# Plain fp32 matmuls, row sums by two additions, one ring and ten held units in a graph Laplacian kernel

## The chip, the cores and the metric

The kernel runs on one core of a Trainium2 chip. The metric is the device time of one execution in microseconds, lower is better; three runs of the kernel before took 3479.13, 3480.76 and 3481.41 us.

## The reference, cut to what matters

N is 8192 nodes, each with 128 features; `adj` is a dense 8192x8192 fp32 matrix (268 MB).

```python
h = relu(layernorm(x))
def lap_mul(A, x):
    d = 1 / sqrt(sum(A, axis=-1))
    return d[:, None] * (A @ (d[:, None] * x))
z  = leaky_relu(lap_mul(adj, h) @ W1 + b1, 0.1)
sq = sum(z * z, axis=-1)
d2 = maximum(sq[:, None] + sq[None, :] - 2 * (z @ z.T), 0)
S  = exp(-sqrt(d2 + 1e-10) / 2)          # only the 4 largest of each row are kept
out = x + lap_mul(S + adj, h) @ W2 + b2
```

So `adj` is summed by rows and multiplied with the scaled h, z.z^T gives the four nearest nodes of each row, and `adj` is multiplied a second time with h scaled by the new degrees, with four gathered neighbour rows added.

## The kernel before, in words

Rows of `adj` come in C = 16 row groups of W = 512 and columns in 64 tiles of 128. A unit (R, c) is row group R and four column tiles, 128x2048 fp32, 1 MB. All loads are issued by SyncE in a hand-written order, and every engine's list of instructions is written out by hand with semaphores between them.

**Stage A** (L345 to L361, L643 to L672, L775 to L834, L974 to L1017). Row group by row group all 16 units are loaded, in `ORDER[R]`: known columns (c < R-1, whose scaled h exists) mixed with columns still unknown, the unit (R, R-1) at place 7, and last the held ones c = R+2, R+1, R. VectorE reduces each unit over its four tiles to `part` (L787, one TENSOR_REDUCE of 128x2048); GpSimd adds the parts to `rsum` (L648); TensorE turns the sums with four small matmuls against ones (`turn_sums`, L999), VectorE and ScalarE take the reciprocal and root, GpSimd refines it (`newton`) and scales h (`scale_h`, L656). Between the sums VectorE also takes mean and variance of the group's h (`norm`, `norm_root`). A unit whose column is known is multiplied at once (L989, plain fp32 matmuls); a held one (R <= c <= R+HOLD, HOLD = 2) stays in one of 6 slots until its column's scale is known, and is then multiplied in a bank of its own and added by VectorE (`add_held`, L821). The other slots form a ring of NF = 8. At place 12 SyncE waits for the normalised h and stores it (L358 to L361), with the later loads queued behind.

**Stage B** (L363 to L372, L496 to L508, L681 to L687, L858 to L861, L1029 to L1045). The 91 units above the diagonal that could not be multiplied in A are loaded again, as pairs of tiles into a ring of 6. From here on the kernel multiplies split numbers: ScalarE rounds a pair to fp32r (`itemH`, L492), VectorE (in later stages also GpSimd, L700) subtracts to get the rest (`itemL`, L854), h is split likewise (`hsH`, `hsL`), and `multiply` runs three fp32r matmuls for each product of tiles:

```python
H, L = itemH[:, g % 2, e], itemL[:, g % 2, e]
pe.matmul(dst, lh[e], H, start=start and e == 0, stop=False)
pe.matmul(dst, lh[e], L, start=False, stop=False)
ins = pe.matmul(dst, ll[e], H, start=False, stop=stop and e == 1)
```

Interleaved with it, z is made for each row group as soon as its sum over the columns is whole (steps `Z_AT`: a matmul of the degrees, one with W1, bias, leaky relu, split to `zTH` and `zTL`, squares, and a matmul that collects the norms in `xrow`). After the last, a short chain makes the norms (L529 to L530, L883 to L889, L1072).

**Similarity** (L1075 to L1090, evictions L538, search L928 and L929). For each of 64 row tiles t, four batches n of four 128x512 outputs: a norm matmul each (L1082; K = 32, the four in different 32-row strips of the array), then three fp32r matmuls each. ScalarE copies the results to `v` (two tiles deep), VectorE takes the eight largest and their places. After every eighth tile come distances, root and exponential, new degrees, the scaled h of that block (`refine`), and its store to `hs_dram` for the gathers. From tile 16 on each batch is followed by one pair of the second product (`c_pair`), a unit of four pairs added to `acc` by VectorE (L899); 16 more units follow the last tile.

**Last stage** (L434 to L452, L607 to L615, L735 to L764, L962 to L970, L1132 to L1148). The remaining four of eight column blocks of the second product, 16 pairs for each row group; for each row tile four indirect gathers on GpSimd (L739), scaled by ScalarE (L594) and summed by VectorE (L954), added by a matmul with the identity (`add_nbrs`, L1118); then chunk add (L960), W2 (`times_w2`, L1128), scaling (L603), and on GpSimd b2 + x and the last add (L746, L752). SyncE loads row group R only after `o_made` says that the last add of R-2 is done (L438).

## Time and profile before

| what | value |
|---|---|
| median of three runs | 3480.76 us (3479.13 to 3481.41) |
| the profiled execution, its own time | 3485.67 us |
| its span | 3483.9 us |
| mean granted TensorE clock | 0.934 of 2.4 GHz |
| busy TensorE / VectorE / ScalarE / GpSimd | 2718.9 / 2902.9 / 1477.0 / 1489.3 us |
| bytes moved | 680 MB, 195 GB/s over the span |

Busy times of TensorE are sums of records that overlap, as each matmul is drained while the next one streams; starts of successive records say what one costs. A plain fp32 matmul leaves two records.

### The profile page before, as it was taken

Reading aid. Unit: us, or ns where it says so; the run is one execution under the profiler, and the core shown is the slowest. Engines: PE = TensorE matmul, PEld = TensorE weight load, DVE = VectorE, ACT = ScalarE, POOL = GpSimd, SP = SyncE. Lnnn points to the kernel's source line nnn. Section 1 sums busy time; section 2 is a strip of 40 time slices with the busy share of each in tenths; the row PEclk is TensorE's granted clock in tenths of the full one; section 3 lists DMA queues with packets and bytes.
Section 4 is the critical chain, followed back from the end, with each engine's and each line's share of the span. In section 5 each row is a group of like instructions: output and inputs, shape, how many; then the busy total and the mean of one; then the engine's idle time right before and its main releaser. Section 6 shows DMA issues by size and latency. Waiting matters only on the chain.

```text
span 3483.9 us, 28266 instructions
## 1 busy us (share of the span) xinstructions
PE 2718.9 (78%) x10064; PEld 1722.0 (49%) x10064; DVE 2902.9 (83%) x1357; ACT 1477.0 (42%) x1813; POOL 1489.3 (43%) x1068
## 2 busy tenths in 40 slices
PE   0345568789988777788799999999999657777776
PEld 0112223334445555555577767776776335555554
DVE  9999999999977666599989989998999346666665
ACT  0000000000026666544466656665665335656665
POOL 3333333333334444200145545454545225766664
PEclk9777788899999999999899999999999899999999
DMA  8576675766747777300034434333434567777766
GB/s 334 230 321 270 264 318 216 314 281 247 316 167 227 232 223 232 97 1 0 30 110 120 116 114 115 115 115 109 115 115 123 173 205 254 293 262 269 290 244 229
DMA packets 171673, 679.98 MB, mean 195 GB/s; under 512 B 20880, under 2 KB 36624, under 8 KB 138768
## 3 DMA queue, kind: packets, MB, share of 16 engines
q1 hardware_dynamic: 162768, 661.19, 53.7%
q0 software_dynamic: 8192, 16.79, 1.4%
q8 instruction: 82, 1.34, 0.2%
q14 instruction: 55, 0.45, 0.0%
q10 hardware_dynamic: 576, 0.20, 0.0%
HBM read 665.52 MB, written 12.58 MB: 195 GB/s over the span
## 4 chain that ended last, share of the span: by engine, by line
PE 37%; DVE 31%; issue 14%; ACT 8%; DMA 5%; POOL 3%; SPq 0%; ACTq 0%; DVEq 0%; POOLq 0%
DVE part L787 15%; ACT itemH L492 6%; PE zz L1086 6%; DVE itemL L854 6%; PE zz L1087 5%; PE zz L1088 5%; DVE I L929 4%; DVE top L928 4%; DMA cring<-adj_in 3%; PE pb L1024 3%; PE pb L1026 2%; PE pb L1025 2%; PE gb L1024 2%; PE zz L1082 2%; PE gb L1026 2%
## 5 line engine op out<-in xcount | busy, mean ns | idle before, releaser
L787 DVE TENSOR_REDUCE part<-unit 128x512 f32<-128x2048 f32 x240 | 867.4, 3674 | 0.0
L989 PE MATMUL gb<-unit,h_all 128*128 128x512 f32 x1088 | 539.2, 655 | 296.7 <-DMA unit<-adj_in 190.2
L538 ACT ACTIVATE v<-zz 128x1024 f32<-128x1024 f32 x512 | 524.4, 1027 | 504.1 <-PE zz L1088 451.5
L700 POOL TENSOR_TENSOR itemL<-cring,itemH 128x1024 fp32r<-128x1024 f32 x204 | 490.0, 2403 | 467.5 <-ACT itemH L492 467.5
L928 DVE MAX8 top<-v 128x8 f32<-128x8192 f32 x64 | 556.2, 8690 | 87.6 <-ACT v L538 87.6
L648 POOL TENSOR_TENSOR rsum<-rsum,part 128x512 f32<-128x512 f32 x240 | 304.7, 1269 | 632.5 <-DVE part L787 632.5
L929 DVE FIND_INDEX8 I<-top,v 128x8 uint32<-128x8192 f32 x64 | 555.9, 8685 | 0.0
L989 PEld LDWEIGHTS gb<-unit,h_all 128*128 128x128 f32 x1088 | 225.3, 211 | 596.5 <-issue 389.8
L854 DVE TENSOR_TENSOR itemL<-dring,itemH 128x1024 fp32r<-128x1024 f32 x256 | 322.2, 1259 | 194.4 <-ACT itemH L492 194.0
L1086 PE MATMUL zz<-zTH 128*128 128x512 f32 x1024 | 439.4, 429 | 0.0
L739 POOL DMA_INDIRECT nbr<-hs_dram,I x256 | 349.8, 1366 | 179.2 <-DVE nsum L954 90.4
L1087 PE MATMUL zz<-zTL,zTH 128*128 128x512 f32 x1024 | 408.8, 399 | 0.0
L1088 PE MATMUL zz<-zTH,zTL 128*128 128x512 f32 x1024 | 407.6, 398 | 0.0
L492 ACT ACTIVATE itemH<-dring 128x1024 fp32r<-128x1024 f32 x256 | 270.8, 1058 | 228.4 <-PE zz L1026 171.6
L854 DVE TENSOR_TENSOR itemL<-bring,itemH 128x1024 fp32r<-128x1024 f32 x182 | 239.6, 1328 | 142.2 <-ACT itemH L492 137.8
L1024 PE MATMUL zz<-itemH,late 128*128 128x512 f32 x512 | 222.6, 435 | 149.3 <-DVE itemL L854 138.3
L492 ACT ACTIVATE itemH<-cring 128x1024 fp32r<-128x1024 f32 x256 | 268.8, 1051 | 127.4 <-DMA cring<-adj_in 123.9
L1024 PE MATMUL pb<-itemH,hsH 128*128 128x512 f32 x512 | 223.7, 437 | 106.5 <-DVE itemL L854 61.0
L466 ACT ACTIVATE rt<-rt 128x4 f32<-128x4 f32 (+1 forms) x40 | 8.2, 206 | 639.6 <-DVE rt L795 509.5
L492 ACT ACTIVATE itemH<-bring 128x1024 fp32r<-128x1024 f32 x182 | 192.6, 1059 | 136.6 <-PE gb L1026 136.6
L1086 PEld LDWEIGHTS zz<-zTH 128*128 128x128 f32 x1024 | 196.9, 192 | 98.7 <-issue 64.3
L686 POOL TENSOR_TENSOR hsL<-h_all,hsH 128x512 fp32r<-128x512 f32 x91 | 151.9, 1669 | 193.6 <-ACT hsH L506 193.6
(115 smaller groups left out, 3849.7 us busy)
## 6 DMA issues: line engine op xcount, KB each, us to landing
unit<-adj_in SPq DMA_DIRECT2D x256, 1024.0 KB, 11.6
cring<-adj_in SPq DMA_DIRECT2D x256, 512.0 KB, 3.6
dring<-adj_in SPq DMA_DIRECT2D x256, 512.0 KB, 7.7
bring<-adj_in SPq DMA_DIRECT2D x182, 512.0 KB, 4.3
h_all<-x_in SPq DMA_DIRECT2D x16, 256.0 KB, 9.3
h_dram<-h_all SPq DMA_DIRECT2D x16, 256.0 KB, 2.2
hrow<-h_dram SPq DMA_DIRECT2D x8, 512.0 KB, 4.6
hs_dram<-hrow SPq DMA_DIRECT2D x8, 512.0 KB, 5.0
```

Source lines behind the costliest of these rows:

```text
L492: act.activation(itemH[:, g % 2], src, ACT.Copy).then_inc(h_ready, 1)
L538: act.activation(v[:, t % 2, p * 2 * W:(p + 1) * 2 * W], zz[(8 * t + p) % 3][:, :], ACT.Copy).then_inc(v_copied, 1)
L700: pool.tensor_tensor(itemL[:, g % 2], cring[:, q % 2], itemH[:, g % 2].bitcast(F32), ALU.subtract).then_inc(pool_l_ready, 1)
L787: dve.reduce_sum(dst, src.rearrange("p j w -> p w j"), AX_X).then_inc(summed, 1)
L854: dve.tensor_tensor(itemL[:, g % 2], src, itemH[:, g % 2].bitcast(F32), ALU.subtract).then_inc(l_ready, 1)
L928: step(dve.max(top8[:, j], v[:, t % 2]))
L929: dve.max_index(I8[:, t], top8[:, j], v[:, t % 2]).then_inc(top_found, 1)
L989: ins = pe.matmul(dst[:, :], h_all[:, c * JT + jt], src[:, jt], start=jt == 0 and (alone or (R, c) == FIRST_OF[R]), stop=jt == JT - 1 and ...
L1024: pe.matmul(dst, lh[e], H, start=start and e == 0, stop=False)
L1086: pe.matmul(dst[s], zTH[:, here], chunk(zTH, c), start=False, stop=False)
L1087: pe.matmul(dst[s], zTH[:, here], chunk(zTL, c), start=False, stop=False)
L1088: ins = pe.matmul(dst[s], zTL[:, here], chunk(zTH, c), start=False, stop=True)
```

## The change

It is a large edit of nearly every engine's list. All splitting goes: matmuls take fp32 operands as they are. The row sum of a unit is two additions on VectorE (`half`, then `part`). HOLD is 3, with ten held slots, and NF is 5; one ring of 1 MB units then serves A, B, the second product and the last stage. The norm matmuls of the similarity have full height (K = 128) and take a selecting matrix for each of the 16 chunks. B has 78 units. Products join the similarity from tile T0 = 24 on, one unit of four tiles behind each batch; their sums are copied by ScalarE and added by GpSimd. Two blocks (4 units a row group) are left for the last stage, where VectorE sums neighbours by two additions and adds b2 and x; GpSimd only gathers. The diff is cut to its core.

```diff
-NF = 8
-HOLD = 2
+NF = 5
+HOLD = 3
...
-B_ROWS = [0, 12, 1, 11, 2, 10, 3, 9, 4, 8, 5, 7, 6]
+B_ROWS = [R for R in [0, 12, 1, 11, 2, 10, 3, 9, 4, 8, 5, 7, 6] if R + HOLD + 1 < C]
...
+CB = 5
+T0 = T - CB * BLK
+C_UNITS = [(R, 2 * b + e) for b in range(CB + 1) for R in range(C) for e in range(2)]
+NCU = 2 * C * CB
+N0U = 2 * C
+D_UNITS = [(R, c) for R in range(C) for c in range(2 * (CB + 1), C)]
+DU = 2 * D_BLKS
+HSB = 3
+RING_UNITS = FIFO + B_UNITS + C_UNITS + D_UNITS
...
+            def ring_load(f):
+                before = f - NF
+                if before < NFA:
+                    u = FIFO[before]
+                    sp.wait_ge(summed, UNIT[u] + 1)
+                    if u in PRODUCT_AT:
                         sp.wait_ge(multiplied, PRODUCT_AT[u] + 1)
                 else:
+                    sp.wait_ge(unit_done, before - NFA + 1)
+                dst, loaded, _ = ring_mem(f)
+                sp.dma_start(dst[:, :, :], unit_src(*RING_UNITS[f])).then_inc(loaded, 16)
...
+            def copy_product(p):
+
+                R = p % C
+                act.wait_ge(unit_done, NBU + 2 * p + 2)
+                if p < C:
+                    act.activation(chunk(acc, R), pb[p % 2][:, :], ACT.Copy).then_inc(p_copied, 1)
+                else:
+                    if p > C + 1:
+                        act.wait_ge(p_added, p - C - 1)
+                    act.activation(ptmp[:, p % 2], pb[p % 2][:, :], ACT.Copy).then_inc(p_copied, 1)
...
+            def add_product(p):
+                R = p % C
+                pool.wait_ge(p_copied, p + 1)
+                pool.tensor_tensor(chunk(acc, R), chunk(acc, R), ptmp[:, p % 2], ALU.add).then_inc(p_added, 1)
...
+                u = C * R + pos
+                if u > 1:
+                    dve.wait_ge(part_made, u - 1)
+                dve.tensor_tensor(half[:, u % 2], src[:, 0:2], src[:, 2:4], ALU.add).then_inc(summed, 1)
...
-                dve.reduce_sum(dst, src.rearrange("p j w -> p w j"), AX_X).then_inc(summed, 1)
+                dve.wait_ge(summed, u + 1)
+                dve.tensor_tensor(dst, half[:, u % 2, 0], half[:, u % 2, 1], ALU.add).then_inc(part_made, 1)
...
-            def multiply(g, dst, lh, ll, start, stop):
-                pe.wait_ge(h_ready, g + 1)
-                wait_low(pe, g)
-                for e in range(2):
-                    H, L = itemH[:, g % 2, e], itemL[:, g % 2, e]
-                    pe.matmul(dst, lh[e], H, start=start and e == 0, stop=False)
-                    pe.matmul(dst, lh[e], L, start=False, stop=False)
-                    ins = pe.matmul(dst, ll[e], H, start=False, stop=stop and e == 1)
-                ins.then_inc(pair_done, 1)
+            def multiply(f, dst, hs, start, stop):
+                src, loaded, count = ring_mem(f)
+                pe.wait_ge(loaded, count)
+                for jt in range(JT):
+                    ins = pe.matmul(dst, hs[jt], src[:, jt], start=start and jt == 0, stop=stop and jt == JT - 1)
+                ins.then_inc(unit_done, 1)
...
-                for s in range(4):
-                    rows = slice(32 * s, 32 * s + 32)
-                    pe.matmul(dst[s], sel[rows, n, :], xrow[rows, :], start=True, stop=False)
+                for k in range(4):
+                    pe.matmul(dst[k], sel[:, 4 * n + k, :], xrow[:, :], start=True, stop=False)
                 here = slice(t * P, (t + 1) * P)
...
+                for k in range(4):
+                    ins = pe.matmul(dst[k], zT[:, here], chunk(zT, 4 * n + k), start=False, stop=True)
...
             for R in range(C):
                 if R == 0:
-                    pe.wait_ge(late_h, 4)
-                    pe.wait_ge(late_l, 4)
+                    pe.wait_ge(hsb_made, NB)
                     pe.wait_ge(v_copied, 8 * T)
+                    pe.wait_ge(small_loaded, 64)
                 if R > 1:
                     pe.wait_ge(u_made, R - 1)
+                for k in range(DU):
+                    b, e = CB + 1 + k // 2, k % 2
+                    multiply(NFA + NBU + len(C_UNITS) + R * DU + k, g2[R % 2],
+                             [hsb[:, b % HSB, e * JT + jt] for jt in range(JT)], k == 0, False)
+                if R:
+                    add_nbrs(R - 1)
+                    times_w2(R - 1)
```

## Rows read from the trace of the kernel before

**Rows 1.** Busy time by stage: us, engines' busy us (instructions), TensorE clock, DMA share, GB/s

```profile
0.00:1021.80 1021.80, 651.53 (x1448) 285.77 (x1448) 996.98 (x420) 40.12 (x86) 365.71 (x411) 0.86 0.67 275
1021.80:1451.50 429.70, 333.68 (x1193) 224.85 (x1192) 276.46 (x232) 274.22 (x335) 197.12 (x121) 0.95 0.70 215
1451.50:1738.50 287.00, 241.70 (x1041) 167.65 (x1040) 269.13 (x54) 137.74 (x138) 7.02 (x7) 0.90 0.03 10
1738.50:2682.50 944.00, 932.25 (x4208) 659.80 (x4208) 870.41 (x234) 592.16 (x604) 480.09 (x224) 0.99 0.40 115
2682.50:2890.30 207.80, 121.08 (x385) 79.73 (x384) 100.43 (x85) 77.40 (x76) 52.98 (x34) 0.89 0.63 190
2890.30:3483.90 593.60, 438.68 (x1792) 304.16 (x1792) 389.50 (x335) 355.38 (x574) 386.38 (x272) 0.99 0.72 263
```

**Rows 2.** Groups of instructions, shapes apart: busy us, mean ns of one, idle before

```profile
L787 DVE TENSOR_REDUCE part<-unit 128x512 f32<-128x2048 f32 x240 | 867.4, 3674 | 0.0
...
L854 DVE TENSOR_TENSOR itemL<-dring,itemH 128x1024 fp32r<-128x1024 f32 x256 | 322.2, 1259 | 194.4 <-ACT itemH L492 194.0
...
L821 DVE TENSOR_TENSOR acc<-acc,hb 128x512 f32<-128x512 f32 x29 | 19.9, 686 | 14.6 <-PE hb L989 14.6
...
L648 POOL TENSOR_TENSOR rsum<-rsum,part 128x512 f32<-128x512 f32 x240 | 304.7, 1269 | 632.5 <-DVE part L787 632.5
```

**Rows 3.** Timeline, VectorE: the first row sums of two successive row groups

```profile
626.83 3.71 DVE L787 TENSOR_REDUCE rsum<-unit 128x512 f32<-128x2048 f32 x1
...
689.54 3.70 DVE L787 TENSOR_REDUCE rsum<-unit 128x512 f32<-128x2048 f32 x1
```

**Rows 4.** Timeline, stage B: GpSimd and VectorE at the same time

```profile
1207.95 1.04 POOL L678 TENSOR_TENSOR dgs<-ident,dinv 128x512 f32<-128x512 f32 x1
...
1208.04 3.18 DVE L854 TENSOR_TENSOR itemL<-bring,itemH 128x1024 fp32r<-128x1024 f32 x2 [1.21 <-ACT itemH L492]
```

**Rows 5.** Timeline, TensorE: plain fp32 records in a row, and after an idle time

```profile
629.36 13.90 PE L989 MATMUL gb<-unit,h_all 128*128 128x512 f32 x32
...
648.82 6.73 PE L989 MATMUL gb<-unit,h_all 128*128 128x512 f32 x8 [5.56 <-POOL h_all L656]
```

**Rows 6.** Timeline, TensorE: first and last of six fp32r records in a row

```profile
2203.69 0.40 PE L1024 MATMUL pb<-itemH,hsH 128*128 128x512 f32 x1
...
2204.84 0.39 PE L1026 MATMUL pb<-itemH,hsL 128*128 128x512 f32 x1
```

**Rows 7.** Busy time in five early microseconds, while slots are free: the last number is GB/s

```profile
20.00:25.00 5.00, 0.00 (x0) 0.00 (x0) 5.00 (x3) 0.00 (x0) 1.74 (x2) 1.00 1.01 424
```

**Rows 8.** Timeline, TensorE: last product of stage B and first similarity

```profile
1438.33 0.39 PE L1026 MATMUL gb<-itemH,hsL 128*128 128x512 f32 x1
...
1451.55 0.80 PE L1082 MATMUL zz<-xrow,sel 32*128 32x512 f32 x4
```

**Rows 9.** Chain that ended last, similarity alone: two successive searches' first halves

```profile
1486.29 8.60 DVE top L928
...
1503.68 8.60 DVE top L928
```

**Rows 10.** Groups of ScalarE: table load ahead of the exponential

```profile
L550 ACT ACT_TABLE_LOAD x8 | 10.3, 1283 | 0.1
```

**Rows 11.** Last stage: chain (two rows), timeline (three rows), group of GpSimd's gathers

```profile
3027.29 1.30 POOL ot L752
...
3028.98 3.90 DMA dring<-adj_in
...
3028.07 1.27 ACT L594 ACTIVATE nbr<-nbr,S 128x128 f32<-128x128 f32 x4
...
3062.11 1.12 ACT L603 ACTIVATE ot<-zz,dinv 128x128 f32<-128x128 f32 x4
...
3045.28 1.06 PE L1118 MATMUL zz<-ident,nsum 128*128 128x128 f32 x8
...
L739 POOL DMA_INDIRECT nbr<-hs_dram,I x256 | 349.8, 1366 | 179.2 <-DVE nsum L954 90.4 <-issue 67.8 <-DMA hs_dram<-hrow 20.1
```

More of the change, by code:

```diff
@@ L164, in gnn_kernel @@
         b1col = sb("b1col", [P, 1])
-        w2s = sb("w2s", [P, D])
-        b2bc = sb("b2bc", [P, D])
         with ExitStack() as first:
-            unit_mem = [sb(f"unit{i}", [P, JT, W], F32, first) for i in range(11)]
-            h_all = sb("h_all", [P, T, D], F32, first)
-            unit_mem += [sb(f"unit{i}", [P, JT, W], F32, first) for i in range(11, 14)]
+            held = [sb(f"held{i}", [P, JT, W], F32, first) for i in range((HOLD + 1) * (HOLD + 2) // 2)]
             rsum = sb("rsum", [P, 2, W], F32, first)
             part = sb("part", [P, 2, W], F32, first)
+            half = sb("half", [P, 2, 2, W], F32, first)
             lt = sb("lt", [P, W], F32, first)
@@ L280, in gnn_kernel @@
         sq_made = sem("sq_made")
-        c_loaded = [sem(f"c_loaded{i}") for i in range(2)]
         zz_ready = sem("zz_ready")
@@ L607, in _ @@
             for R in range(C):
[L608 to L613 removed]
+                for r in range(JT):
+                    scale_nbr(R * JT + r)
+                    if R and r == 1:
                         scale_out(R - 1)
@@ L948, in _, with add_product @@
-            add_unit(NCU + N0U - 1)
+            degrees(NB - 1)
+            def add_product(p):
+                R = p % C
+                dve.wait_ge(unit_done, NBU + 2 * p + 2)
+                dve.wait_ge(p_added, p - 2 * C + 1)
+                dve.tensor_tensor(chunk(acc, R), chunk(acc, R), pb[p % 2][:, :], ALU.add).then_inc(p0_added, 1)
+            for p in range(C * CB, C * (CB + 1)):
+                add_product(p)
             def sum_nbr(t):
                 dve.wait_ge(nbr_scaled, t + 1)
+                nb = nbr[:, t % NBUF].rearrange("p (a k) d -> p a (k d)", a=2)
+                dve.tensor_tensor(nhalf[:, t % 2].rearrange("p k d -> p (k d)"), nb[:, 0], nb[:, 1],
+                                  ALU.add).then_inc(half_made, 1)
@@ L960, in add_chunk, with with_b2 @@
                 dve.tensor_tensor(chunk(acc, R), chunk(acc, R), g2[R % 2], ALU.add).then_inc(u_made, 1)
-            for R in range(C):
-                for k in range(2 * BLK):
-                    g = R * 2 * BLK + k
-                    low(NBP + CP + CP0 + g, dring[:, g % DRING])
-                    if k % 4 == 3:
-                        sum_nbr(R * JT + k // 4)
-                    if R and k == 7:
+            def with_b2(R):
+                dve.wait_ge(xin_loaded[R % 2], 16 * (R // 2 + 1))
+                xg = xin[:, R % 2]
+                dve.tensor_tensor(xg, xg, b2bc[:, :].unsqueeze(1).to_broadcast([P, JT, D]), ALU.add).then_inc(xin_made, 1)
@@ L969, in _, with finish @@
+            def finish(R):
+                dve.wait_ge(o_scaled, R + 1)
+                dve.wait_ge(xin_made, R + 1)
+                og = ot[:, R % 2]
+                dve.tensor_tensor(og, og, xin[:, R % 2], ALU.add).then_inc(o_made, 1)
+            dve.wait_ge(small_loaded, 64)
+            for R in range(C):
+                for r in range(JT):
+                    sum_nbr(R * JT + r)
+                    if R and r == 0:
                         add_chunk(R - 1)
+                    if r == 1:
+                        with_b2(R)
+                    if R and r == 2:
+                        finish(R - 1)
@@ L1040, in _ @@
                             pe.wait_ge(group_added, k - 1)
[L1041 to L1045 removed]
+                    multiply(NFA + n, gb[k % 2][:, :], [h_all[:, c * JT + jt] for jt in range(JT)],
+                             first_unit, c == C - 1)
                 for i in range(C):
@@ L1083, in sim_batch @@
                 here = slice(t * P, (t + 1) * P)
-                for s in range(4):
-                    c = 4 * n + s
-                    pe.matmul(dst[s], zTH[:, here], chunk(zTH, c), start=False, stop=False)
-                    pe.matmul(dst[s], zTH[:, here], chunk(zTL, c), start=False, stop=False)
-                    ins = pe.matmul(dst[s], zTL[:, here], chunk(zTH, c), start=False, stop=True)
-                    if s % 2:
+                for k in range(4):
+                    ins = pe.matmul(dst[k], zT[:, here], chunk(zT, 4 * n + k), start=False, stop=True)
+                    if k % 2:
```

537 lines of the change are left out of this document (159 added, 378 removed).

## The prediction

> **What bounds the kernel now.** I cut the span at the first instruction of each stage and took busy time, clock and DMA rate per stage [rows 1]. Stage A is every adj load with its row sum and the products it allows: VectorE is busy 997 of 1022 us, on the row sums, one at 3.67 us [rows 2]. A row group (16 units) lasts 62.7 us, 58.2 of it sums; 4.5 is norm, root and two held adds [rows 3]. Stage B (430 us) and the last stage (594 us) are bound by handing over: ScalarE rounds a pair, VectorE subtracts (1.23 us for 128x1024, [rows 2]), TensorE multiplies; no engine is full. Similarity alone (287 us) is VectorE's search: tile to tile 17.39 us [rows 9]. Similarity with products (944 us for 48 tiles, 19.7 each) is TensorE, busy 932.
>
> **What a matmul costs.** Busy time misleads here, since records overlap; I read starts. A plain fp32 128x512 is two records. Thirty-two records take 13.90 us, so a record steps on by 0.43 (0.16 of the total is the last one's end) and a matmul costs 0.86 us, a unit of four 3.44, at the 2.4 GHz level. After 5.56 us idle, eight records took 6.73: 1.2 GHz, and the whole first unit costs twice [rows 5]. Five fp32r steps take 1.15 us, 0.23 each [rows 6]. So the removed form (three fp32r) cost 0.69 and the new one 0.86: TensorE gets more work, and every splitting pass on ScalarE, VectorE and GpSimd goes.
>
> **Stage A.** Now 178 product units (136, and 42 held pairs instead of 29). Group R asks TensorE for n units: 4, 6, 8 for R = 2 to 4, then R+4: 19 for R = 15, 66 us with the 1.05 us of turning sums (eight small records, like those of [rows 11]). The loads: 1 MB at the 424 GB/s of an early, unhindered window is 2.47 us [rows 7], with x in and h out 40.7 per group. The sum becomes two additions, 1.23 and 0.69 (128x512, [rows 2]): 1.95 instead of 3.64. If that were all, VectorE would take 37 us and the loads would bind.
>
> It is not all. Both additions read two SBUF tiles, and GpSimd adds each part beside them (1.27 us, [rows 2]), which reads SBUF too. In [rows 4] GpSimd starts 1.04 us of such work and VectorE two 1.23 additions 0.09 later: these take 3.18 instead of about 2.46, and the first can only have ended 1.0 after GpSimd did. They take turns, and the blocked one wins about 0.2 back. By the rows a unit is 1.23+0.69+1.27 = 3.19 us less two such handovers, about 2.85. The Trainium skill (SBUF — State Buffer, Who interferes with whom) says that a DVE instruction with two SBUF inputs contends with a GpSimd one that reads SBUF; its section on the two sides calls the shared ports an exclusive lock, the second instruction blocking for the whole of the first. The trace agrees on the turns (3.18 for 2.46) and not on the whole length; by the full block a unit would be 3.19 us and the total some 50 us above mine. Fifteen of those and one of 1.9 are 44.7; what stood between sums 4.5, the third held add 0.7 (128x512, [rows 2]), less 3 where GpSimd adds under work that reads one tile, plus 4.2 for GpSimd's two scalings of 128x512 (up to 1.27 each) and eight small root steps, which now take turns too: 51. Last, the ring: slots 12 to 15 are held ones, reloaded only after the fourth product of a burst that waits for the scaled h of the group before, cold: 6.8+3*3.44 = 17.1, then about 4.9 for the load (3.9 for half a unit behind x in [rows 11], and its other half 1.2), 22 us from the burst's start, in which VectorE has work for some 17. I add 5: 56 us per group. Groups 0 to 2, with less beside the sums: 152. Groups 3 to 10: 8*56.5 = 452. Groups 11 to 15 go at TensorE's pace (57, 57, 60.5, 63.5, 66.5): 305. Start 7, four units after the last load 14. **A: 930** (was 1022). Bounds: 830 with nothing shared (TensorE-bound from group 9, loads before), 985 with the full block.
>
> **Stage B.** 78 units (was 91 in pairs) at 3.44 are 268; fifteen z pairs and norms, 3*0.86 each, 39; then the chain from last product to first similarity, which keeps its links, 13.2 [rows 8]. Loads are 2.47 a unit and hide. What the chain's z-splitting cost lay beside it. **B: 320** (was 430).
>
> **Similarity alone**, now 24 tiles. A batch is four norm matmuls of full height, 0.92, and four fp32, 3.44: 4.36, a tile 17.4. That equals VectorE's 17.39 [rows 9]; I allow 1.5 us more in every eighth tile, for distances and degrees, and 3 for a cold start: 422. (Before, 16 tiles took 287, 17.9 each with the start.) Four 32-row norm matmuls formerly went side by side; the 0.92 is their successors' whole price,, since the whole batch is TensorE's. Whether changing between fp32r and fp32 costs more no row shows; bounds 0 and 0.2 us twice a batch (about one fp32r step), 0 to 100 us over all 256 batches; I take 0, since fp32r and fp32 both step by their column time.
>
> **Similarity with products**, 40 tiles. Each batch carries a unit: 7.8 us, a tile 31.2 (was 19.7 with half as much product): 1248, and 6 for waits that just resolve. ScalarE, VectorE and loads (1 MB in 7.8 us) have room, and GpSimd's adds too. **1254 and 422 together: 1676** (was 1231).
>
> **Products of the sixth block**: 32 units, 110. The third product waits until VectorE has copied two; VectorE first ends its last search (17.4), distances, root and exp with a table load of 1.28 [rows 10], degrees: 24 after the last similarity, while TensorE has work for 17. Seven idle, then a cold unit, 3. **120** (was 208).
>
> **Last stage.** 16 rows of four units, 13.8, before 16 pairs. Gathers on GpSimd are 1.37 each, with up to 0.3 of issue between (67.8 us over all, [rows 11]): 6.7 a tile at most, 27 a row. But there is a loop: SyncE loads row R only when the add for row R-2 is done; TensorE multiplies row R before it takes the neighbours of R-1; only then come chunk add, W2, scaling and the add of R-1. Worked out: half-unit landing 3.90 plus 1.2 for its second half plus 0.4 issue, 5.5; cold unit and three warm, 17.1; neighbours 1.1; chunk add 0.8; W2 1.1; ScalarE's scaling 1.2; ScalarE's next neighbours 1.35; two short additions 0.8; last add 0.7 [rows 11, 2]: 30 us with handing over. TensorE idles about 10 us in it, so the cold unit comes each time. First two rows 35, 14*30 = 420, end with a store 10. **D: 465** (was 594).
>
> **Sum**: 930+320+1676+120+465 = 3511 us span, against 3483.9. The profiled run took 3485.7, 1.8 more than its span, and the median of three is 3480.8; by the same distance I say **3508**, 0.8% slower. TensorE's 450 us more in the similarity stages eat 92+110+88+129 saved elsewhere.
>
> **Rivals.** (1) Nothing is shared in stage A: for it, the row sums of before always ran beside GpSimd at an even 1.27; against it, they read one tile, and [rows 4]. Groups at 44, then TensorE: A 830, 3408. It decides from a saving of 2.5 us a group on (54 instead of 56.5). (2) The last loop stays warm: 14*3.4 less, and with fewer cold bursts in A some 50 in all: 3460. Against: a shorter idle time than its 10 us was followed by the low clock [rows 5]. (3) Full blocking, or a price for changing matmul kinds: 3540 to 3600, take 3560. For it: 256 batches multiply any slip; clocks of 0.86 to 0.95 in A and B show that TensorE seldom starts warm. (4) The change doesn't do what it says: matmuls on plain fp32 could not run otherwise, the row sums are certain; the only such case is that the five-slot ring starves TensorE in the product stages, which need 1 MB in 7.8 us where 2.5 suffice. Nothing more than 2 in 100.
>
> **Numbers.** Forecast 0.45 (3475 to 3540), rival 1 0.15, rival 2 0.12, rival 3 0.26, rival 4 0.02. The sides of no change are 3474 and 3488 (0.2% is about what can be told from no change). Faster: rivals 1 and 2, and 0.03 of the forecast: 0.30. Same 0.08; slower 0.62. The range leaves out the ends of rivals 1 and 3: 3410 to 3590.
>
> **What would show it.** Row groups of about 56 us, with GpSimd's adds and VectorE's additions stretched beyond 1.27 and 1.23 or 0.69; a group at 44 makes rival 1 right. Batches of 7.8 us with no gap between kinds. Last rows at 30 us with the first unit at 1.2 GHz. TensorE about 2.9 ms of pure steps. If similarity with products takes 31.2 a tile and the total is still off by over 60, A or the loop is wrong.

## The result and the profile after

The changed kernel takes **3449.29 us** (median of 4 runs, 3447.80 to 3453.26) against 3479.95 for the kernel before (4 runs, 3478.92 to 3481.41) on the same chip: ratio 0.9913, 95% interval 0.9896 to 0.9931. It is 0.9% faster. I had forecast 3508 us, 0.8% slower. The profiled run has a span of 3447.4 us.

First the windows view, cut at the first instruction of each stage as in [rows 1] (columns as there):

```profile
0.00:897.50 897.50, 668.99 (x1553) 298.42 (x1554) 712.35 (x681) 37.17 (x82) 514.59 (x409) 0.91 0.79 315
897.50:1216.90 319.40, 311.14 (x724) 137.21 (x724) 35.12 (x56) 32.25 (x50) 16.62 (x16) 0.99 0.71 240
1216.90:1637.00 420.10, 419.94 (x1155) 218.61 (x1153) 399.05 (x84) 201.69 (x201) 5.41 (x10) 1.00 0.05 19
1637.00:2885.00 1248.00, 1247.30 (x3201) 606.18 (x3199) 710.36 (x157) 383.31 (x426) 93.01 (x88) 1.00 0.40 134
2885.00:3002.90 117.90, 112.28 (x256) 49.69 (x257) 25.89 (x25) 8.34 (x21) 19.27 (x22) 0.97 0.94 337
3002.90:3447.40 444.50, 289.73 (x769) 141.60 (x767) 74.59 (x177) 89.75 (x304) 233.03 (x240) 0.81 0.53 196
```

| stage | before | forecast | after | after less forecast |
|---|---|---|---|---|
| A | 1021.8 | 930 | 897.5 | -32.5 |
| B | 429.7 | 320 | 319.4 | -0.6 |
| similarity alone | 287.0 | 422 | 420.1 | -1.9 |
| similarity with products | 944.0 | 1254 | 1248.0 | -6.0 |
| sixth block | 207.8 | 120 | 117.9 | -2.1 |
| last stage | 593.6 | 465 | 444.5 | -20.5 |
| span | 3483.9 | 3511 | 3447.4 | -63.6 |

Against before, the two similarity stages give away 437.1 us and the other four win 124.3, 110.3, 89.9 and 149.1: 36.5 in all. Both sides of the forecast's sum were there. It took the four winnings 56 us too small, and 53 of those lie in A and in the last stage.

**Stage A.** The groups of instructions up to 900 us (busy us, mean ns of one, idle before), the rows that answer to [rows 2]:

```profile
L548 POOL TENSOR_TENSOR rsum<-rsum,part 128x512 f32<-128x512 f32 x240 | 411.9, 1716 | 350.4 <-DVE part L648 347.3 <-POOL rsum L548 0.4
L637 DVE TENSOR_TENSOR half<-fifo 128x1024 f32<-128x1024 f32 x198 | 282.3, 1426 | 51.8 <-DMA fifo<-adj_in 51.1
L648 DVE TENSOR_TENSOR part<-half 128x512 f32<-128x512 f32 x240 | 264.4, 1102 | 34.9 <-POOL rsum L548 9.7 <-DVE half L637 0.9
L637 DVE TENSOR_TENSOR half<-held 128x1024 f32<-128x1024 f32 x58 | 92.1, 1587 | 72.0 <-DMA held<-adj_in 72.0
```

GpSimd's add went from 1269 ns to a mean of 1716, and VectorE's additions stand above the 1.23 and 0.69 us that they take alone. The timeline of one unit shows how (start, us, engine):

```profile
382.48 1.21 DVE L637 TENSOR_TENSOR half<-fifo 128x1024 f32<-128x1024 f32 x1
382.64 2.18 POOL L548 TENSOR_TENSOR rsum<-rsum,part 128x512 f32<-128x512 f32 x1 [0.63 <-DVE part L648]
383.80 1.57 DVE L648 TENSOR_TENSOR part<-half 128x512 f32<-128x512 f32 x1
```

Read the ends. VectorE's first addition ends at 383.69. GpSimd, which began 0.16 later than it, ends at 384.82, 1.13 behind it, though its add takes 1.27 alone. VectorE's second addition begins at 383.80 and ends at 385.37, 0.55 behind GpSimd. The three take 2.89 us one after the other. GpSimd's adds follow each other by 2.8 us there: the forecast's 2.85 for a unit where the engines meet. A second addition that is hindered takes 1.57, an unhindered one 0.69, so a mean of 1102 says that 47 of 100 were. Further units are hindered in their first addition instead, where GpSimd's add got in ahead of it:

```profile
385.45 1.26 POOL L548 TENSOR_TENSOR rsum<-rsum,part 128x512 f32<-128x512 f32 x1 [0.63 <-DVE part L648]
385.57 2.22 DVE L637 TENSOR_TENSOR half<-fifo 128x1024 f32<-128x1024 f32 x1
387.90 0.69 DVE L648 TENSOR_TENSOR part<-half 128x512 f32<-128x512 f32 x1
```

Counted in VectorE's timeline of row groups 3 to 10, of 120 units behind the first of a group 51 are hindered in the second addition, 26 in the first, 8 in both and 35 in neither. The two additions take 2.57 us in the mean of the 120.

The row groups start (first row sum, L648) at 8.45, 59.10, 112.09, 165.62, 217.06, 270.63, 322.61, 377.12, 429.05, 481.01, 532.95, 585.08, 637.53, 693.63, 753.00 and 812.30 us. Groups 3 to 10 last 52.4 us on average; I had said 56.5. In all eight together VectorE stands 41.7 us for held units, 5.2 a group. From 637.53 on they are 56.1 to 59.4 apart and are TensorE's. VectorE's idle time in the group that begins at 377.12, and what SyncE does in it:

```profile
408.02 0.33 SPq L322 DMA_DIRECT2D held<-adj_in  x1
412.57 0.33 SPq L327 DMA_DIRECT2D h_dram<-h_all  x1
412.81 1.39 DVE L637 TENSOR_TENSOR half<-held 128x1024 f32<-128x1024 f32 x1 [2.37 <-DMA held<-adj_in]
412.99 1.36 SPq L322 DMA_DIRECT2D held<-adj_in  x3
418.06 1.23 DVE L637 TENSOR_TENSOR half<-held 128x1024 f32<-128x1024 f32 x1 [2.19 <-DMA held<-adj_in]
```

The first held slot is reloaded at 408.02, after the burst's fourth product, as forecast, and VectorE stands 2.37 us for it. The other three are issued only at 412.99, behind the store of h (L327), and VectorE stands 2.19 more. The 4.6 us here, and the mean of 5.2, agree with the 5 of the forecast, but about half of the 4.6 has another cause, which I had not seen. Nor did the burst start cold here, as I had it: its first unit took 3.67 us, after an idle time of 0.86. In groups 3 to 10 only two of the eight bursts began at the low clock (6.19 and 6.54 us for the first unit; the others 3.6 to 3.7).

**Similarity with products** is TensorE's, as forecast (timeline; four norm matmuls L919, four zT matmuls L922, one unit L870):

```profile
2307.03 1.49 PE L919 MATMUL zz<-xrow,sel 128*128 128x512 f32 x4
2308.36 3.60 PE L922 MATMUL zz<-zT 128*128 128x512 f32 x8
2311.79 3.60 PE L870 MATMUL pb<-fifo,hsb 128*128 128x512 f32 x8
2314.82 1.49 PE L919 MATMUL zz<-xrow,sel 128*128 128x512 f32 x4
```

A batch is 7.79 us from norm to norm; 0.92 + 3.44 + 3.44 is 7.80. Going from fp32r to fp32 and back costs nothing that the batch shows.

**Sixth block** (timeline). TensorE stands 6.32 us, which is the size I gave it. But a load released it, and it worked on for 44.67 us without a further wait, past VectorE's first copy-and-add at 2902.70:

```profile
2884.33 0.33 SPq L353 DMA_DIRECT2D hsb<-h_dram  x1
2884.70 50.09 SPq L339 DMA_DIRECT2D fifo<-adj_in  x17
2890.62 44.67 PE L870 MATMUL pb<-fifo,hsb 128*128 128x512 f32 x98 [6.32 <-DMA fifo<-adj_in]
2902.70 0.65 DVE L774 TENSOR_TENSOR acc<-acc,pb 128x512 f32<-128x512 f32 x1
```

**Last stage** (timeline, one round of the loop; [rows 11] of before):

```profile
3093.25 0.69 DVE L804 TENSOR_TENSOR ot<-ot,xin 128x512 f32<-128x512 f32 x1
3094.33 2.08 SPq L339 DMA_DIRECT2D fifo<-adj_in  x4
3099.93 15.80 PE L870 MATMUL zz<-fifo,hsb 128*128 128x512 f32 x32 [9.72 <-DMA fifo<-adj_in]
...
3118.60 1.14 ACT L506 ACTIVATE ot<-zz,dinv 128x128 f32<-128x128 f32 x4 [17.54 <-PE zz L962]
3121.66 0.69 DVE L804 TENSOR_TENSOR ot<-ot,xin 128x512 f32<-128x512 f32 x1
```

It is the loop of the forecast, link by link: load 5.6 us, products, neighbours 1.05, chunk add, W2, scaling, last add, 28.4 us here and 28.7 in the mean of 14 rows. I had 30. The granted clock of the stage is 0.81: each row starts at 1.2 GHz after 9.4 to 9.8 us of idleness. How long it stays there differs from row to row. In this one the weight loads step by 0.85 us until 3103.5 (granted clock 0.50), and the clock is 1.00 after that: the products took 15.8 us, not the 17.1 of my cold first unit. In the row before, the clock is 0.50 to 3076 and they took 16.83:

```profile
3070.56 16.83 PE L870 MATMUL zz<-fifo,hsb 128*128 128x512 f32 x32 [9.57 <-DMA fifo<-adj_in]
...
3101.77 0.34 PEld L870 LDWEIGHTS zz<-fifo,hsb 128*128 128x128 f32 x1 [0.52 <-issue]
3102.62 0.34 PEld L870 LDWEIGHTS zz<-fifo,hsb 128*128 128x128 f32 x1 [0.52 <-issue]
```

Over the 14 rows that start cold the products take 15.4 to 17.0 us, 16.2 in the mean; in six of them 16.8 to 17.0, nearly my 17.1.

### The profile page after: what moved, and what is told of

It reads as the page before. It is cut to its first block, busy times and chain, and to the rows that moved or that the text cites. A ratio compares the mean times of both kernels' runs of the same rounds, so it can differ in the third digit from the quotient of the medians.

```text
span 3447.4 us, 20741 instructions
## 1 busy us (share of the span) xinstructions
PE 3049.4 (88%) x7652; PEld 1451.7 (42%) x7652; DVE 1957.4 (57%) x1178; ACT 752.5 (22%) x1084; POOL 881.9 (26%) x785
## 4 chain that ended last, share of the span: by engine, by line
PE 72%; DVE 15%; DMA 7%; issue 2%; POOL 1%; ACT 1%; SPq 1%; DVEq 0%; ACTq 0%; POOLq 0%
PE pb L870 19%; PE zz L922 18%; PE gb L836 9%; PE gb L870 8%; PE zz L870 7%; DMA fifo<-adj_in 6%; PE zz L919 5%; DVE I L765 5%; DVE top L764 5%; DVE half L637 3%; PE hb L836 2%; DMA held<-adj_in 1%; PE zdb L836 1%; DVE part L648 1%; PE zwb L836 1%
## 5 line engine op out<-in xcount | busy, mean ns | idle before, releaser
L922 PE MATMUL zz<-zT 128*128 128x512 f32 x2048 | 920.6, 592 | 0.0
L870 PE MATMUL pb<-fifo,hsb 128*128 128x512 f32 x1536 | 687.9, 594 | 6.3 <-DMA fifo<-adj_in 6.3
L836 PE MATMUL gb<-fifo,h_all 128*128 128x512 f32 x960 | 446.7, 624 | 127.6 <-DMA fifo<-adj_in 127.6
L922 PEld LDWEIGHTS zz<-zT 128*128 128x128 f32 x2048 | 388.1, 190 | 391.7 <-issue 367.9
L548 POOL TENSOR_TENSOR rsum<-rsum,part 128x512 f32<-128x512 f32 x240 | 411.9, 1716 | 350.4 <-DVE part L648 347.3
L870 PEld LDWEIGHTS pb<-fifo,hsb 128*128 128x128 f32 x1536 | 292.7, 191 | 375.4 <-issue 375.4
L919 PE MATMUL zz<-xrow,sel 128*128 128x512 f32 x1024 | 381.0, 493 | 0.2 <-ACT v L455 0.2
L870 PE MATMUL zz<-fifo,hsb 128*128 128x512 f32 x512 | 254.9, 662 | 134.6 <-DMA fifo<-adj_in 134.6
L836 PEld LDWEIGHTS gb<-fifo,h_all 128*128 128x128 f32 x960 | 189.9, 201 | 372.7 <-issue 231.2
L637 DVE TENSOR_TENSOR half<-fifo 128x1024 f32<-128x1024 f32 x198 | 282.3, 1426 | 51.8 <-DMA fifo<-adj_in 51.1
L648 DVE TENSOR_TENSOR part<-half 128x512 f32<-128x512 f32 x240 | 264.4, 1102 | 34.9 <-POOL rsum L548 9.7
L870 PE MATMUL gb<-fifo,h_all 128*128 128x512 f32 x624 | 272.7, 592 | 0.0
L919 PEld LDWEIGHTS zz<-xrow,sel 128*128 128x128 f32 x1024 | 193.5, 189 | 144.0 <-issue 96.9
L870 PEld LDWEIGHTS zz<-fifo,hsb 128*128 128x128 f32 x512 | 108.3, 215 | 272.0 <-issue 272.0
L870 PEld LDWEIGHTS gb<-fifo,h_all 128*128 128x128 f32 x624 | 118.6, 190 | 149.2 <-issue 149.2
```

Of the source, the lines that this page charges most:

```text
L548: pool.tensor_tensor(rsum[:, R % 2], rsum[:, R % 2], part[:, a % 2], ALU.add).then_inc(part_added, 1)
L637: dve.tensor_tensor(half[:, u % 2], src[:, 0:2], src[:, 2:4], ALU.add).then_inc(summed, 1)
L648: dve.tensor_tensor(dst, half[:, u % 2, 0], half[:, u % 2, 1], ALU.add).then_inc(part_made, 1)
L836: ins = pe.matmul(dst[:, :], h_all[:, c * JT + jt], src[:, jt], start=jt == 0 and (alone or (R, c) == FIRST_OF[R]), stop=jt == JT - 1 and ...
L870: ins = pe.matmul(dst, hs[jt], src[:, jt], start=start and jt == 0, stop=stop and jt == JT - 1)
L919: pe.matmul(dst[k], sel[:, 4 * n + k, :], xrow[:, :], start=True, stop=False)
```

## Experiments

Each starts from the changed kernel (3449.3 us, ratio 0.9913 to the kernel before). Ratios are to the kernel before, timed beside each.

My theory after the result: the steps on TensorE and the size of the waits were right, VectorE's work per unit in A was taken too dear, and the cold start in the last stage too. Rivals: nothing is shared in A at all (rival 1 of the forecast), or the last stage is bound by the gathers and no loop.

### Stage A: is it the shared access?

**GpSimd's adds shrunk to 8 columns.** Most row sums then lack 15 of their 16 parts.

```diff
-pool.tensor_tensor(rsum[:, R % 2], rsum[:, R % 2], part[:, a % 2], ALU.add)
+pool.tensor_tensor(rsum[:, R % 2, 0:8], rsum[:, R % 2, 0:8], part[:, a % 2, 0:8], ALU.add)
...
-step(dve.tensor_copy(rows, ...))
+step(dve.tensor_scalar(rows, ..., 1.0, None, ALU.add))
```

> GpSimd adds only the first 8 of 512 columns of each part to the row sums, so most row sums lack 15 of their 16 parts (one is added to each, so that none is zero); all else of stage A stays. Theory (VectorE's two additions and GpSimd's one take turns, which costs VectorE some 0.6 us a unit: 1426 and 1102 ns in the changed kernel's rows against 1.23 and 0.69): the two additions fall to about 1.23 and 0.69 us, the row groups 3 to 10 from 52.4 to about 44 us, where the loads (40.7 by rate) are next; the later groups stay at TensorE's 57 to 60; 897.5 becomes about 840, the total about 3395. Rival 'nothing is shared, the stretched means are waits': additions unchanged, group 52, total 3449. Rival 'the reload at the end of TensorE's burst sets the group': additions short, but groups stay at 50 to 52.

Measured: 3398.43 us (3397.79 to 3403.74), ratio 0.9772, 0.9756 to 0.9788. The groups of instructions before 1000 us:

```profile
L637 DVE TENSOR_TENSOR half<-fifo 128x1024 f32<-128x1024 f32 x198 | 244.8, 1236 | 122.4 <-DMA fifo<-adj_in 122.2
L648 DVE TENSOR_TENSOR part<-half 128x512 f32<-128x512 f32 x240 | 168.8, 703 | 25.6 <-DVE half L637 0.9
L637 DVE TENSOR_TENSOR half<-held 128x1024 f32<-128x1024 f32 x58 | 71.8, 1238 | 103.2 <-DMA held<-adj_in 103.2
```

The additions fall to 1236 and 703 ns. The sharing is what stretched them, and it costs 51 us. But groups 3 to 10 went to 48.4 us, not 44: only the first four are at 44 to 45, where a unit follows a unit by 2.48 us and VectorE waits for each load (1 MB in 2.48 us, 423 GB/s). VectorE's idle time for held slots rose from 72 to 103 us, and in groups 3 to 10 it stands 11 us a group for loads. So the groups ran into a second bound, the reloads, and rival 1 would have been wrong by its own number too (A 830; here similarity starts at 1165.2, so with the 319 of B, A takes 846).

**Row sums by VectorE alone**, a version that computes all:

```diff
-    rsum = sb("rsum", [P, 2, W]); part = sb("part", [P, 2, W])
+    rsum = sb("rsum", [P, 2, 2, W])
...
     dve.tensor_tensor(half[:, u % 2], src[:, 0:2], src[:, 2:4], ALU.add)
-    dve.tensor_tensor(part[:, a % 2], half[:, u % 2, 0], half[:, u % 2, 1], ALU.add)
+    dve.tensor_tensor(rsum[:, R % 2], rsum[:, R % 2], half[:, u % 2], ALU.add)
...
-    add_part(R, pos)
```

> GpSimd adds no parts at all: VectorE adds the 128x1024 half sum into a running 128x1024 sum (1.23 + 1.23 us a unit), and TensorE turns both halves of it (8 small matmuls instead of 4). VectorE's own work a unit grows from 1.92 to 2.46 us, but nothing of GpSimd's stands beside it. If turns are the cost: 15*2.46 + 1.23 + about 5 = 43.5 us of VectorE a group, so groups 3 to 10 at 44 to 47 us and the total 40 to 55 us under the changed kernel, 3395 to 3410. If nothing is shared: the two additions at 1426 and 1102 ns were something else, VectorE has 0.5 us a unit more to do, groups at 52 to 60, total 3449 to 3520.

Measured: 3408.99 us (3404.22 to 3413.10), ratio 0.9793, 0.9777 to 0.9810. VectorE has more to do and the kernel is 40 us faster. Groups 0 to 3 last 44 us, 3 to 10 49.8 on average, for which I had said 44 to 47.

**The reduction again**, one part undone:

```diff
-dve.tensor_tensor(half[:, u % 2], src[:, 0:2], src[:, 2:4], ALU.add)
...
-dve.tensor_tensor(dst, half[:, u % 2, 0], half[:, u % 2, 1], ALU.add)
+dve.reduce_sum(dst, src.rearrange("p j w -> p w j"), AX_X)
```

> Undoes one part: each row sum is one reduction over four tiles again (3.64 to 3.67 us in the kernel before), GpSimd adds the parts beside it. Theory: groups 0 to 12 go back to 62.7 us, later ones too, as TensorE's 57 to 60 hides under it; stage A 62.7*16 + about 25 = 1030 us instead of 897.5, total about 3580 us. The reductions stay at 3.67 and GpSimd's adds fall back to an even 1.27 us. Rival (the row sums are not what binds A): total under 3500.

Measured: 3585.37 us (3585.18 to 3587.23), ratio 1.0307, 1.0289 to 1.0324. Groups last 63.1 us; before 1000 us the rows are

```profile
L644 DVE TENSOR_REDUCE part<-fifo 128x512 f32<-128x2048 f32 x181 | 655.7, 3678 | 0.1
L548 POOL TENSOR_TENSOR rsum<-rsum,part 128x512 f32<-128x512 f32 x237 | 301.1, 1270 | 632.1 <-DVE part L644 632.1
```

In these rows the reduction hinders nobody and is hindered by nobody. The two additions are worth 136 us of the whole change; without them it would be 3% slower than before.

**Six held units instead of ten** (`HOLD = 2`, the rest of the memory idle).

> Six held units instead of ten (the rest of the memory lies idle, the ring keeps five slots): 13 products of a row group's own third neighbour move from stage A to stage B. Theory: stage B grows by 13*3.44 = 44.7 us (319.4 to 364); of the 13 products, 8 lie in the groups where VectorE binds and give nothing back, 5 in TensorE's and give 17 us, VectorE's 13 additions of 0.69 about 6 more, so A falls by 17 to 25 us and the total rises by 20 to 28 us, 3469 to 3477. Rival (TensorE's burst and the reload behind it set every group): groups 3 to 10 shorter by 3.44 us each, A falls by 45, total 3449.

Measured: 3484.38 us (3478.59 to 3487.67), ratio 1.0013, 1.0004 to 1.0023: 35 us more, where I expected 20 to 28. By the timeline B's first product starts at 886.4 us and similarity at 1250.5, so B grew by 44.7, but A gave back 11, not 17 to 25: groups 3 to 10 stay at 52.6, and only three late ones are shorter (54.2, 55.6 and 55.8 instead of 56.1, 59.4 and 59.3). In groups 3 to 10 the extra held product cost nothing.

### Stage A: what is the rest of a group?

**The sums turned one step earlier** on three engines.

```diff
-if R and pos == 2: turn_sums(R - 1)      # TensorE
+if R and pos == 1: turn_sums(R - 1)
...
-if R and pos == 3: sums_root(R - 1)      # VectorE
+if R and pos == 2: sums_root(R - 1)
...
-if R and pos == 4: scale_h(R - 1)        # GpSimd
+if R and pos == 3: scale_h(R - 1)
```

> One step earlier on three engines: TensorE turns the sums of the group before after the first unit of a row group (not the second), VectorE takes its root steps after the third unit's sum (not the fourth), GpSimd scales h after its third add. TensorE's burst of four products then starts about 3 us sooner, and with it the reload of the held slots, for which VectorE stands idle 4.6 us a group (2.37 and 2.19 in the group that starts at 377.12). Theory (the reload is one of the two things that make a group 52 us): groups 3 to 10 fall to 49 to 50, 8*3 = 15 to 30 us less in all, 3420 to 3435. Rival (VectorE's work alone sets the group, its idle time moves elsewhere): 3444 to 3450.

Measured: 3452.91 us (3451.71 to 3455.67), ratio 0.9917, 0.9904 to 0.9931: nothing. The group that starts at 377.79 shows where it went:

```profile
412.19 1.62 DVE L637 TENSOR_TENSOR half<-held 128x1024 f32<-128x1024 f32 x1 [0.91 <-DMA held<-adj_in]
413.42 0.33 SPq L327 DMA_DIRECT2D h_dram<-h_all  x1
413.84 1.35 SPq L322 DMA_DIRECT2D held<-adj_in  x3
419.10 1.23 DVE L637 TENSOR_TENSOR half<-held 128x1024 f32<-128x1024 f32 x1 [3.43 <-DMA held<-adj_in]
```

The first stand fell from 2.37 to 0.91 us, the second rose from 2.19 to 3.43. The theory that the burst alone holds back the reload falls. Three of four reloads are queued on SyncE behind a store that waits for ScalarE's last step of the norm.

**The store of h moved behind the group's last load**, alone and with the earlier turn.

```diff
-if pos == 12:           # store of h
+if pos == C - 1:        # store of h
```

> SyncE's store of h, which waits for ScalarE's last norm step (412.5 us in the group that starts at 377.12), is issued after the row group's last load instead of three loads before it. Theory (this wait, not TensorE's burst, holds back the second to fourth held reload): VectorE's idle time for held loads falls by about 2.2 us a group, groups 3 to 10 to 50, 15 to 20 us less in all, 3430 to 3435. Rival (the burst binds, as I had forecast, or VectorE's own work): 3446 to 3452.

> The same store move with the earlier turn of the sums (which alone gave nothing: the first reload's idle fell from 2.4 to 0.9 us, the second's, behind the store, rose from 2.2 to 3.4). Theory (both are needed: first reload by the burst, the others by the store's wait): VectorE idles under 2 us a group for held loads, groups 3 to 10 at 48 to 49, 3415 to 3430. Rival (VectorE's work sets the group at 52, idle time only moves): 3446 to 3452.

Measured: 3430.42 us (3430.00 to 3431.69), ratio 0.9857, 0.9842 to 0.9872, and with the earlier turn 3424.98 (3423.75 to 3428.21), ratio 0.9845, 0.9831 to 0.9858. VectorE's first additions on held units, of the first kernel and then of the second:

```profile
L637 DVE TENSOR_TENSOR half<-held 128x1024 f32<-128x1024 f32 x58 | 96.9, 1671 | 37.0 <-DMA held<-adj_in 37.0
```

```profile
L637 DVE TENSOR_TENSOR half<-held 128x1024 f32<-128x1024 f32 x58 | 101.7, 1753 | 20.3 <-DMA held<-adj_in 20.3
```

The idle time for held slots falls from 72 over 37 to 20 us, and the time by 19 and 24. The totals came as expected, their place only in part: groups 3 to 10 went to 51.0 and 50.7 us (I had said 50, and 48 to 49), and about half of the gain lies in groups 0 to 2. The earlier turn, which gave nothing alone, moves similarity's start from 1197.3 to 1190.8 us on top of the store's edit (that its 5 us in the medians are a gain, the intervals leave open).

### Similarity: the norms

```diff
-pe.matmul(dst[k], sel[:, 4 * n + k, :], xrow[:, :], start=True, stop=False)
+pe.matmul(dst[k], sel[32 * k:32 * k + 32, n, :], xrow[32 * k:32 * k + 32, :], start=True, stop=False)
```

> Undoes one part: the norms of a batch come from four fp32r matmuls of 32 rows, as in the kernel before, instead of four of 128. Theory: side by side, the four cost 0.39 to 0.69 us less a batch than 0.92 (before: last product to norms 0.32, norms to first zT step 0.44, less a normal step 0.23; or, at best, one step of 0.23 for all four). In the 160 batches that carry a product that is 62 to 110 us; the 24 tiles of similarity alone stay at VectorE's 17.39 and give only their 0.1 a tile. Total 3340 to 3387. Rival (a price for changing kinds that the full-height form avoids): no gain, or a loss, 3449 or more.

Measured: 3402.21 us (3399.06 to 3403.84), ratio 0.9777, 0.9762 to 0.9792. A batch of the product stage, norm to norm:

```profile
2308.16 0.51 PE L921 MATMUL zz<-xrow,sel 32*128 32x512 f32 x4
2308.59 3.70 PE L924 MATMUL zz<-zT 128*128 128x512 f32 x8
2312.13 3.60 PE L872 MATMUL pb<-fifo,hsb 128*128 128x512 f32 x8
2315.66 0.51 PE L921 MATMUL zz<-xrow,sel 32*128 32x512 f32 x4
```

It is 7.50 us against 7.79: 0.29 times 160 batches is 46, nearly all of the 47 gained; the 24 tiles of similarity alone give 2. It is less than my 62. Four norms side by side cost 0.63 us of the batch (7.50 less 6.87), not one step of 0.23. The full-height norms are a plain loss of this change; that they share a batch with fp32 matmuls costs nothing either way.

### Sixth block: two waits side by side

First the loads: four of the block's ring loads ahead of the last block's h.

```diff
-hsb_load(NB - 1)
 for k in range(N0U):
+    if k == 4:
+        hsb_load(NB - 1)
     ring_load(f)
```

> SyncE issues four ring loads of the sixth block before it waits for the slot of the last block's scaled h, not behind that wait. Theory, from the changed kernel's trace (TensorE idle 2884.3 to 2890.6 and released by a load): the 6.3 us go, with 1.5 to 3 us of slow first steps, so 5 to 9 us less, 3440 to 3444. Rival, as I had predicted it (TensorE waits for VectorE's last search, distances and degrees before its third product, 24 us after the last similarity): no change, as TensorE then waits for the third product instead, 3449.

Measured: 3452.72 us (3448.97 to 3453.05), ratio 0.9922, 0.9909 to 0.9936: no change, the rival. The profile (TensorE, timeline) has the forecast's wait in the place of the load's:

```profile
2904.12 31.26 PE L871 MATMUL pb<-fifo,hsb 128*128 128x512 f32 x68 [5.38 <-DVE acc L775]
```

Then the other: ScalarE copies and GpSimd adds the block's first two products, instead of VectorE behind its last search; alone, and with the loads' edit.

> Only the second of those edits: ScalarE and GpSimd take the sixth block's first two products from VectorE. By my prediction's mechanism (TensorE stands for VectorE's last search, distances and degrees) this alone would give 6 us or more, 3443; by the changed kernel's trace the load binds (idle released by it at 2890.6) and VectorE's copy has no one waiting: 3449, no change.

> Two edits at the start of the sixth block: four of its loads ahead of the wait for the last h slot (as in the earlier run, where that alone gave nothing, since TensorE then stood 5.4 us for VectorE's copy), and its first two products are copied by ScalarE and added by GpSimd, like those of the blocks before, instead of VectorE. Theory (two waits lie side by side at this place, and the second one hides the first): with both gone TensorE idles under 1 us there, 6 to 9 us less in all, 3440 to 3443. Rival (the gain is given back later, by the gathers' start or the last loads): 3449.

Measured alone: 3452.20 us (3449.99 to 3456.86), ratio 0.9917, 0.9904 to 0.9931, no change; TensorE stands 6.35 us for the load. Both: 3441.55 us (3439.27 to 3444.75), ratio 0.9886, 0.9871 to 0.9902. There TensorE does not stop:

```profile
2880.89 31.49 PE L876 MATMUL pb<-fifo,hsb 128*128 128x512 f32 x73
```

Two waits of 6.3 and 5.4 us overlapped. Removing either is worth nothing, removing both 8 us by the medians (11 against the run with the second edit alone, timed beside it). The forecast's wait was real, and stood behind another.

### Last stage: is it the loop?

```diff
+for k in range(DU):
+    ring_load(f)
+    f += 1
...
 if R > 1: sp.wait_ge(o_made, R - 1)
 sp.dma_start(xin[:, R % 2], tiles(x, R))
-for k in range(DU):
-    ring_load(f)
-    f += 1
```

> One order on one queue is changed: in the last stage SyncE issues row R's four ring loads before it waits for the finished add of row R-2, not behind it. Theory (the loop finish, load 5.5, products 15.4 to 17, neighbours, chunk add, W2, scaling, add makes 28.5 us a row): TensorE no longer idles 9.6 us ahead of a row; what is next is GpSimd's gathers, 16 at 1.25 us = 20, with hand-overs 21 to 22 a row. 14*7 = about 95 us less, total 3345 to 3365. Rival (the gathers bind already): no change, 3449. The cold start of a row's products may stay, since TensorE is then busy 16 of 21 us.

Measured: 3329.74 us (3327.66 to 3333.68), ratio 0.9570, 0.9555 to 0.9584: 120 us from the order of one queue, more than I expected. The finishing adds (timeline, four rows apart):

```profile
3116.11 0.69 DVE L804 TENSOR_TENSOR ot<-ot,xin 128x512 f32<-128x512 f32 x1
...
3197.44 0.69 DVE L804 TENSOR_TENSOR ot<-ot,xin 128x512 f32<-128x512 f32 x1
```

20.3 us a row, and GpSimd's gathers follow each other by 1.25 (sixteen are 20.0): the loop is gone and the gathers bind. Part of the cold start went with it: in eight of fourteen rows the products take 13.9 us, in the others 14.8 to 15.9.

### Together

The four edits that were meant to help at first:

> The four edits together that are meant to help: row sums without GpSimd, norms of 32 rows, the last stage's loads ahead of the wait, and the sixth block's loads ahead of the last block. They lie in four stages that follow each other, so they should add: 45 + 80 + 95 + 7 = 227 us, 3222 (range 3170 to 3270). If they share a cause (TensorE's clock, the loads) the sum is less.

Measured: 3234.50 us (3232.31 to 3236.38), ratio 0.9293, 0.9279 to 0.9308. Alone they gave 40, 47, 120 and nothing, 207 in all; together 215. To within 8 us they add.

With the earlier turn and the second edit at the sixth block as well:

> All edits together: row sums without GpSimd, norms of 32 rows, the last stage's loads ahead of the wait, both edits at the sixth block, and the earlier turn of the sums. Against the run with four of them (3234.5): 6 to 8 us for the sixth block, and 15 to 30 for the earlier turn, where VectorE idled 6.6 us a group for held reloads: 3200 to 3215. If the late groups' TensorE time takes it back: 3228.

Measured: 3226.81 us (3220.02 to 3228.79), ratio 0.9269, 0.9255 to 0.9283: 8 us by the medians and 16 by the profiled spans (3233.9 and 3218.2), not the 20 to 35. Groups 3 to 10 went only from 49.5 to 48.8 us. Then the store:

> The fastest kernel so far (3226.8) with the store move. There h is normalized earlier (ScalarE at 408.6 against the first reload at 410.2), so the store's wait costs only 1.0 us between the first and the second reload: 3215 to 3225, a gain of 0 to 10.

Measured: **3211.08 us** (3210.72 to 3213.99), ratio 0.9227, 0.9213 to 0.9241. It is the fastest here, 7.7% under the kernel before. The medians fell by 16 us, the profiled spans by 6 (3218.2 and 3212.1) and similarity's start by 7; I had expected up to 10.

**A step too far.** The burst also two units earlier in the load order: `merged.insert(min(5, len(merged)), R - 1)` instead of `min(7, ...)`.

> As that, and a row group's burst stands two units earlier in the load order (place 5, not 7). Without sharing VectorE idled 4.04 us for the first reload, issued when TensorE's fourth product of the burst was done at 410.0, and the burst had waited only for TensorE's order. If the burst binds there: groups 5 to 11 fall from 50 to 47 us, 15 to 25 us less, 3195 to 3210. If the scaled h is late by then (393.4 us against a burst that could start at 389): 5 to 10 less.

Measured: 3280.40 us (3278.22 to 3282.58), ratio 0.9424, 0.9410 to 0.9439: 69 us slower. VectorE's groups before 900 us:

```profile
L642 DVE TENSOR_TENSOR half<-fifo 128x1024 f32<-128x1024 f32 x182 | 221.9, 1219 | 189.1 <-DMA fifo<-adj_in 189.0
L642 DVE TENSOR_TENSOR half<-held 128x1024 f32<-128x1024 f32 x58 | 70.8, 1220 | 0.8 <-DMA held<-adj_in 0.7
```

Held slots are there in time now, 0.8 us of idleness. The stall moved to the ring, from 68 us (in the kernel of 3211) to 189. My reading of the trace: the units loaded behind the burst need products of their own, so the five slots stay occupied as long as TensorE is busy with it (in the group that starts at 361.81 VectorE stands 9.21 us for one ring load), and groups 3 to 10 last 55.3 us. That a longer ring would cure it was not tried; the memory is full.

## Why the prediction was wrong

**The step that failed** is the sum of stage A's row group ("51 ... I add 5: 56 us per group"), and in it the term of VectorE's work, "fifteen of those", at "about 2.85" a unit. That the engines take turns is right, and so is 2.85 where GpSimd's add meets a second addition (2.8 in the timeline). Not every unit pays it. In groups 3 to 10 the two additions take 2.57 us in the mean, 4.2 a group under mine, and eight times that is 34: of 120 units, 35 met nothing, and 26 were hindered in the first addition alone, which adds 0.7 to 1.1 us. I let the steady state run through the whole group. In the group that starts at 377.12, four units met nothing, for four reasons: one follows the group's first unit, whose sum GpSimd does not add (377.73); one follows VectorE's norm steps, beside which GpSimd caught up (400.88); one ran while GpSimd was at its own root steps (408.43); one followed a wait for a load (418.06). Groups 3 to 10 took 419.5 instead of 452 us, which is all of A's 32.5 (groups 0 to 2 took 6 more, the rest 6 less). A small part of it, 4 us, is arithmetic: the terms add to 56.0, and the sum took 56.5. The other parts of a group took some 0.6 us more than I had.

**The stall of 5 us** was right in size (4.6 in the group shown, 5.2 in the mean), and that was partly luck. Its cause was half right: the burst holds back the first reload, and the store of h in SyncE's queue the other three. The cold first unit that I put into the burst was there in only two of the eight groups, and the store's wait stood in its place. I had not counted that store among the things that a load is queued behind, though it stands in the kernel's list.

**The last stage**, 20.5 us too high: the loop was right and its 120 us are shown by the experiment. Its row takes 28.7 us and not 30, which over 14 rows is 18 of the 20.5. Most of that is the cold start: I gave 1.2 GHz to the whole first unit, as in [rows 5], where eight records took 6.73, and had 17.1 for the products of every row. They took 16.2 in the mean, since the slow stretch was often shorter, though not always.

**Right**: B at 320 (319.4). A batch at 7.8 and nothing for changing kinds. The 0.92 for norms. **Right by luck**: the 120 of the sixth block (117.9), as the wait that I had named stood behind one of the same size that I had missed. And the 24 tiles alone at 422 (420.1): the allowances that I named add to 425, and neither showed up (a tile takes 17.44 us, the first one 18.3). Rival 2's number, 3460, is the nearest to 3449, but not by its mechanism: the loop did not stay warm, each row began at 1.2 GHz, and the shorter slow stretches gave some 13 us. Rival 1's group of 44 us came only in the first four groups, even with GpSimd's adds all but gone. Of rival 3, the full block is nearer to the trace than I had it: where the engines meet, the second one has all its work but 0.14 us ahead of it. The Trainium skill (SBUF — State Buffer, Who interferes with whom) says that a DVE instruction with two SBUF inputs contends with a GpSimd one that reads SBUF, and calls it an exclusive lock. The trace agrees, with 2.89 us for three instructions that take 3.19 one by one. The bound that I drew from it, 3.19 for each unit, was wrong because of how often they meet.

**Why the sign turned.** Terms of 437 us against and 474 for leave 36; an error of 4 us in each of eight groups and of 1.3 in each of fourteen rows, 50 in all, is more than that. Nearly all errors had the same sign, as costs that do not always fall due had been taken in full. My bounds for A (830 to 985) held the value; the chance given to "faster" was 0.30.

## What to carry to other kernels

Where two engines hinder each other, cost the meeting from one pair of rows, and then count how many pairs can meet, since waits, other steps between the additions and other work of the second engine undo some. In a queue that is worked in order, look for the store or small load that waits for a slow producer: here two such places cost 19 and 120 us, and the engines that the loads were for stood idle. When an edit at a stall gives nothing, look at the next releaser in its trace before giving up the theory: at the start of the sixth block only both edits together paid, and in stage A the first edit had moved the wait to the next load.

## What the runs showed of the hardware that was not expected

GpSimd's smallest operations are hindered as well. With row sums by VectorE alone, its root steps of 128x4 took 0.87 to 1.18 us each, where they take 0.20 undisturbed, so a chain of four grew from 0.8 to 4.3 us:

```profile
391.31 0.87 POOL L537 TENSOR_TENSOR rt<-rt 128x4 f32<-128x4 f32 x1 [31.42 <-ACT rt L402]
392.25 1.18 POOL L538 TENSOR_TENSOR rt<-rt,rowsum 128x4 f32<-128x4 f32 x1
```

The idle time ahead of a cold start does not tell how long TensorE then runs slow. In the last stage all 14 rows start after 9.4 to 9.8 us of idleness, and the weight loads reach the pace of 2.4 GHz 2.7 to 6.1 us after the first one. After the shorter idle time of [rows 5], 5.56 us, all eight records of the first unit ran slow. Loads alone, with VectorE waiting for each, ran at 1 MB in 2.48 us (423 GB/s) over successive units.
